# GpSimd's second mask ahead of the last rotary sum, and half of v's projection at unit 8 instead of 13

**Profiler page.** One profiled execution on the slowest core, in us unless ns is written; L12 is line 12 of the kernel. 1 busy time (PEld: TensorE's weight loads), 2 busy tenths in 40 slices (PEclk: granted clock), 3 DMA queues, 4 the chain that ended last, 5 costly groups with the idle time before them and its releaser, 6 DMA issues.

```text
span 762.7 us, 13986 instructions
## 1 busy us (share of the span) xinstructions
PE 692.4 (91%) x4272; PEld 534.2 (70%) x4273; DVE 473.6 (62%) x1302; ACT 284.7 (37%) x523; POOL 248.8 (33%) x299
## 2 busy tenths in 40 slices
PE   7786998999999999999998767899999999999994
PEld 6654766677656776666665446688888888888884
DVE  5668584666876666866677727376666555555553
ACT  4344454433545434554246514333333222222220
POOL 4632332533344415234352224042222321111111
PEclk9989999999999999999999999999999999999998
DMA  7474558214063304543055723022323011211110
GB/s 230 111 212 136 150 153 172 79 42 115 29 190 83 83 12 127 146 130 82 1 141 137 243 89 112 1 80 69 83 83 110 32 42 55 68 56 55 57 54 28
DMA packets 45545, 73.92 MB, mean 97 GB/s; under 512 B 12343, under 2 KB 14519, under 8 KB 45504
## 3 DMA queue, kind: packets, MB, share of 16 engines
q1 hardware_dynamic: 40512, 60.81, 30.1%
q0 software_dynamic: 4128, 12.64, 4.5%
q10 hardware_dynamic: 864, 0.00, 0.1%
HBM read 30.37 MB, written 18.68 MB: 64 GB/s over the span
## 4 chain that ended last, share of the span: by engine, by line
PE 69%; DVE 10%; issue 7%; POOL 5%; ACT 3%; DMA 3%; SPq 1%; POOLq 0%; DVEq 0%; ACTq 0%
PE A L544 11%; PE A L546 10%; PE A L545 10%; PE num L655 4%; PE B L616 4%; PE C L640 3%; PE den L655 3%; POOL rope L1104 2%; PE num L546 2%; PE num L544 2%; PE num L545 2%; DMA arena<-rope 2%; PE den L544 2%; PE den L546 2%; PE den L545 2%
## 5 line engine op out<-in xcount | busy, mean ns | idle before, releaser
L544 PE MATMUL A<-arena 128*128 128x512 f32 (+2 forms) x460 | 175.5, 382 | 16.8 <-DVE arena L1497 6.5
L1287 DVE CUSTOM_DVE_ANT_0 B<-B,cst 128x128 f32<-128x128 f32 (+3 forms) x256 | 122.4, 510 | 87.4 <-PE B L616 84.8
L545 PE MATMUL A<-arena 128*128 128x512 f32 (+2 forms) x460 | 169.1, 368 | 0.0
L546 PE MATMUL A<-arena 128*128 128x512 f32 (+2 forms) x460 | 169.0, 367 | 0.0
L544 PEld LDWEIGHTS A<-arena 128*128 128x128 f32 x460 | 89.2, 194 | 37.2 <-issue 18.3
L546 PEld LDWEIGHTS A<-arena 128*128 128x128 f32 x460 | 89.0, 193 | 14.5
L545 PEld LDWEIGHTS A<-arena 128*128 128x128 f32 x460 | 89.6, 195 | 11.6
L616 PE MATMUL B<-arena 96*128 96x256 f32 (+2 forms) x256 | 78.4, 352 | 17.6 <-DVE mx L1287 8.9
L640 PE MATMUL C<-arena 128*128 128x256 f32 (+2 forms) x256 | 86.7, 356 | 4.0 <-ACT arena L926 1.4
L1113 POOL TENSOR_SCALAR_AFFINE_SELECT probsA<-probsA 128x512 f32<-128x512 f32 x32 | 20.3, 636 | 191.5 <-ACT probsA L942 138.0
L616 PEld LDWEIGHTS B<-arena 96*128 96x128 f32 x256 | 46.3, 191 | 36.6 <-DVE mx L1287 24.5
(11 more groups left out here) (183 smaller groups left out, 1364.3 us busy)
## 6 DMA issues: line engine op xcount, KB each, us to landing
arena<-rope SPq DMA_DIRECT2D x192, 128.0 KB, 2.5
sorted_rows<-ybuf SPq DMA_DIRECT2D x20, 256.0 KB, 4.6
rows<-sorted_rows SPq DMA_DIRECT2D x19, 257.0 KB, 3.0
probsB<-x_rows SPq DMA_DIRECT2D x16, 256.5 KB, 2.6
rows<-in_x_dram SPq DMA_DIRECT2D x4, 1024.0 KB, 8.0
x_in<-in_x_dram SPq DMA_DIRECT2D x3, 1024.0 KB, 10.4
x_in<-in_ctx_dram SPq DMA_DIRECT2D x2, 1024.0 KB, 7.9
rope<-in_ctx_dram SPq DMA_DIRECT2D x2, 1024.0 KB, 8.2
```

What stands on the lines that cost most here:

```text
L544: pe.matmul(o, l_hi, r_hi, start=first, stop=False)
L545: pe.matmul(o, l_hi, r_lo, start=False, stop=False)
L546: return pe.matmul(o, l_lo, r_hi, start=False, stop=last)
L1287: a = dve.tensor_tensor_reduce(scores, scores, mask[:, S - w:S], 1.0, -3.0e38, ALU.add, ALU.max, mx[:, qt, h:h + 1])
```

**Old kernel.**

- median of three runs: 771.09 us (767.07 to 774.22)
- profiled execution, device time: 764.4 us
- profiled execution, span: 762.7 us
- TensorE matmul busy: 692.4 us, 91%
- VectorE busy: 473.6 us, 62%
- ScalarE busy: 284.7 us, 37%
- GpSimd busy: 248.8 us, 33%
- TensorE's share of the chain that ended last: 69%
- mean granted TensorE clock: 0.975

**Computes.**

```python
qkv = x @ w_qkv + b_qkv
q, k, v = jnp.split(qkv.reshape(B, S, H, 3 * hd).transpose(0, 2, 1, 3), 3, axis=-1)
q = q * cos + rotate_half(q) * sin
k = k * cos + rotate_half(k) * sin
logits = jnp.einsum('bhqd,bhkd->bhqk', q, k) / math.sqrt(hd)
logits = jnp.where(causal, logits, jnp.float32(-9000000000000000.0))
attn = jnp.einsum('bhqk,bhkd->bhqd', jax.nn.softmax(logits, axis=-1), v)
x = _layernorm(x + attn.transpose(0, 2, 1, 3).reshape(B, S, D) @ w_o + b_o)
```

**Modification.** In the steps with g of 0, 2 and 3 the first half of v's projection moves from unit 13 to unit 8; the second half stays at the end of the step, and g of 1 and 4 keep their places. In every step that rotates q and k, GpSimd's mask of the second key tile moves from behind the rotation of k to between its cosine product and its sum.

```diff
-        PROJECT_UNIT = {0: Q_AND_K | {13: (2, 0), J: (2, 1)}, 1: Q_AND_K | {6: (2, 0), 8: (2, 1)},
-                        2: Q_AND_K | {13: (2, 0), J: (2, 1)}, 3: Q_AND_K | {13: (2, 0), J: (2, 1)},
+        PROJECT_UNIT = {0: Q_AND_K | {8: (2, 0), J: (2, 1)}, 1: Q_AND_K | {6: (2, 0), 8: (2, 1)},
+                        2: Q_AND_K | {8: (2, 0), J: (2, 1)}, 3: Q_AND_K | {8: (2, 0), J: (2, 1)},
                         4: Q_AND_K | {13: (2, 0), J: (2, 1)}}
...
-            def turned(s, g, c, use):
+            def turned(s, g, c, use, mask_between=False):
 
                 a, b = rope[:, g % 2, c, 0, :], rope[:, g % 2, c, 1, :]
                 pool.wait_ge(rope_swap, 2 * s + c + 1)
                 pool.tensor_tensor(b, b, cos_t, ALU.mult).then_inc(rope_cos, 1)
+                if mask_between:
+                    diagonal(s - 2, 1)
                 pool.wait_ge(a_read, read_by_dve(use))
                 pool.wait_ge(rope_cos, 2 * s + c + 1)
                 pool.tensor_tensor(a, a, b, ALU.add).then_inc(rope_sum, 1)
...
                 diagonal(s, 0)
                 if more >= 2:
                     turned(s + 2, g, 0, step_qkv(b, g, 0))
-                    turned(s + 2, g, 1, step_qkv(b, g, 1))
-                diagonal(s, 1)
+                    turned(s + 2, g, 1, step_qkv(b, g, 1), True)
+                else:
+                    diagonal(s, 1)
```

**Outcome.** New time over old: 1.0073, so slower.

Six runs of the changed kernel have a median of 775.12 us (774.04 to 776.16), six of the kernel before 768.03 us (764.75 to 774.22). The ratio is 1.0073, with a 95% interval from 1.0040 to 1.0106. All ratios in this document are estimated from the single runs outside the chip's slower state and are not the quotient of two medians (which would be 1.0092 here). The profiled execution took 775.99 us with a span of 774.2 us, against 764.4 and 762.7 us. The profiled execution of before lies 3.6 us under that kernel's median, so the two spans differ by more (11.5 us) than the medians do (7.1 us).

What follows compares the result with a forecast made beforehand. The prediction took TensorE to bound the kernel, with at most 5.1 us to be had from its two short waits. It counted 0.36 us in each of seven steps, 2.5 us, and forecast 768.5 us, within 764 to 773.

Steps and rivals of the forecast that it cites:

- TensorE bounds the kernel: Steps where v's half moves: TensorE rests only 0.27 us for maxima and 0.46 us for the second mask, seven times.
- the two edits remove the same wait: Second key tile: the earlier mask removes the 0.46 us wait, and v's half at unit 8 covers that same wait.
- half of v's projection at unit 8 delays the second tile's sums by 0.3 us: Second to third key tile: sums 0.3 us later, TensorE waits for the third mask, third sums start 0.36 us earlier.
- the sum of 7 x 0.36 = 2.5 us: Seven steps where v's half moves: 0.36 us won in each at the third tile's sums, 2.5 us in all.
- the mask's move does nothing in the other seven steps: Other seven steps where the mask moves: TensorE has no wait for it, later rotation has microseconds of slack; no gain.
- The prediction's own rival: Unit 13 without v's half: TensorE stands some 1 us in each of seven steps, 778 us; slower by over 1%: 0.05.

**Why the prediction was wrong.**

**Main cause.** The forecast was 768.5 us, 2.5 us won; measured were 775.12 us against 768.03. Moving half of v's projection out of unit 13 brought the last key tile's exponentials, and with them GpSimd's fourth mask and residual sum, 0.9 us earlier in the six steps with g of 2 and 3. There they overlap VectorE's two small negations of the row maxima. These last 0.60 and 1.20 us instead of 0.17 and 0.18, each until the GpSimd instruction it meets ends, and TensorE stands 1.5 us ahead of the aux transposes, which carry the negated maxima into the next step. Net, such a step is 0.97 us longer, 5.8 us in six, of the 7.1 us between the medians. With the second residual sum narrowed from 512 to 16 columns (the bias of the others left out) and all else as in the changed kernel, the second negation took 0.18 us, the wait was 0.49 us and the kernel 763.87 us, a ratio of 0.9937 to the kernel before, where the changed kernel is at 1.0073. Of that difference 1.0 us in each of the six steps is the wait; the rest, stretches at the lower TensorE clock and a wait for a transfer among it, is not isolated. With v's half moved alone the kernel was slower too, 771.99 us at a ratio of 1.0040, with the same waits. With only the residual sum put ahead of the fourth mask in the kernel before, and neither edit of the change, it was slower as well, 772.75 us at 1.0045: VectorE's instructions were stretched there too, and TensorE waited 0.43 to 0.80 us for the negations.

The Trainium skill bears on this in "SBUF — State Buffer", section "Who interferes with whom": VectorE and GpSimd share a port pair, which is taken for a whole instruction. A VectorE tensor_scalar, under certain conditions on its operands, and an instruction with two SBUF inputs are named there as contending for it. The traces agree with that: the two negations and the low part of the rotation are of these kinds, and stretched (0.17 to 0.60, 0.18 to 1.20, 0.69 to 1.75 us). The row maxima read scores from PSUM and only their mask from SBUF. Of the 64 that are 512 columns wide in after, the 48 that ran at least partly under a GpSimd instruction had a median of 0.70 us and a maximum of 0.73, the 16 others a median of 0.69. No run tests the port against another way in which the two engines could block each other.

**Point by point.**

- That TensorE bounds the kernel, and that it has two waits, of 0.27 us for the maxima and 0.46 us for GpSimd's second mask, seven times: right. The wait for the mask went. The one for the maxima did not go but came two units later, and longer, 0.40 us.
- That the two edits remove the same wait, the one for the second mask, and not two: it is absent with either alone. But the edits were summed up as one gain, and they are not worth the same: the mask alone made the kernel faster, 759.85 us (0.9892, from 0.9816 to 0.9968), and v's half is what makes it slower.
- That half of v's projection at unit 8 delays the second tile's sums by 0.3 us, that TensorE then waits for the third mask, and that the third tile's sums start 0.36 us earlier than before: the mechanism was right (TensorE waits 0.30 us for that mask), the sizes were 0.16 and 0.60 us.
- **The step that failed** is the one from the third tile's sums to the end of the step: the sum of 7 x 0.36 = 2.5 us ended at those sums and took the 0.36 us as kept to the end of the step. It gave VectorE's negations and the transposes behind them no term, and so carried over VectorE's durations from the old trace into a new overlap with GpSimd. The 0.60 us won up to there became 0.97 us lost by the aux transposes, in six of the seven steps. The trace of before already had one such overlap, elsewhere, with a negation of 0.61 us.
- That the mask's move does nothing in the other seven steps, with g of 1 and 4: five held to 0.1 us. The first with g of 1 was 0.57 us longer, as its wait for VectorE's work on the output weights grew from 6.50 to 7.16 us and took back the 0.67 us that the step ahead of it had won; with v's half at unit 8 that wait was 7.13 to 7.16 us in three kernels, with it at unit 13 it was 6.21 to 6.50 us in three. The second was 2.1 us longer: it has a wait for the maxima of 0.89 us, where 0.36 us stood before, and a stretch at the lower clock behind it. No run isolates why; a wait of 0.82 us turned up at the same place in the third batch of a kernel with neither edit, the one with the residual sum ahead of the fourth mask.
- The prediction's own rival, given a chance of 5%, was that TensorE stands about 1 us a step for exponentials, third mask and negated maxima, for 778 us. It named the right place, and its time is close to what was measured, in part by luck: its reason was that nothing covers the exponentials and the mask any more, and for those TensorE waits only 0.30 us. The reason that counts starts from a gap that can be read in the trace of before: the fourth mask began 0.47 us after the negations had ended, and the change brought it 0.92 us forward.

**What the clock added.** Attention is 10.0 us longer in the profile of the changed kernel, and the six steps' 0.97 us give 5.8 of them. Three stretches at the lower clock, in two steps with g of 3 and one with g of 1, give about 1.5 us each, 4.5 in all. The longer wait for the maxima in the last of them adds 0.5, and 0.6 us are taken off by a wait for a transfer that fell from 2.73 to 2.12 us. Behind that transfer's wait both profiles have one more such stretch. With only the mask moved, and with the narrowed sum, the profiles have none between 100 and 400 us. That the new waits bring such stretches on is not shown. Of the six waits of 1.5 us two are followed by one, with v's half moved alone one of six, and where the residual sum was put ahead of the fourth mask in the kernel before, three stretches stand right behind the old pair of waits of 0.27 and 0.48 us.

**What to carry to other kernels.**

Before work is moved so that another engine's queue runs earlier, list what will overlap what: a pair of engines that can block each other has to be read from both timelines at once, and a duration from the old trace holds only for the old overlap. Short instructions on the critical chain are the ones to protect: here a negation of 0.18 us that met a sum of 1.26 us took 1.20 us. So the bulk work with slack (here the residual sum) is better put where the other engine does what was not stretched (here the row maxima) or is idle. When one of two edits removes a wait by itself, test it without the other.

**What the runs showed of the hardware.**

- A VectorE instruction held up by one of GpSimd is shown by the profile as a longer instruction and not as idle time with a releaser: 16 elements a partition took 0.17 us or 1.20 us. The sign in so short an instruction is that both end together (257.12 and 257.09); the rotation's low part, which takes 0.69 us by itself, ended 0.55 us after the sum that it met. It acts on GpSimd too: the fourth mask took 0.81 us instead of 0.64 where it began under the rotation's low part.
- A stretch at the lower TensorE clock cost about 1.5 us. Two came at waits of 1.5 us, one of them after 4 us in which TensorE was busy for 2.76, but three came behind waits of only 0.27 and 0.48 us, two of them after 4 us in which it was busy for 3.6. So the cost of a short wait can be more than its own length. Which waits are followed by such a stretch and which are not stays open: the same pair of waits was followed by one in three of seven cases in one trace and in none of seven in that of the kernel before.
